# Output weight Wo of a cross-attention block: turned in row order, packed by its store to DRAM

**Profile.** One profiled execution on the slowest core, in us unless ns is written; L12 is line 12 of the kernel. 1 busy time (PEld: TensorE's weight loads), 2 busy tenths in 40 slices (PEclk: granted clock), 3 DMA queues, 4 the chain that ended last, 5 costly groups with the idle time before them and its releaser, 6 DMA issues.

```text
span 596.8 us, 9207 instructions
## 1 busy us (share of the span) xinstructions
PE 556.4 (93%) x3112; PEld 473.0 (79%) x3112; DVE 359.7 (60%) x700; ACT 263.5 (44%) x707; POOL 136.1 (23%) x199
## 2 busy tenths in 40 slices
PE   6889959999999999999999989988999999999997
PEld 6779858787897787897787888776788887888885
DVE  3587449976469976569976579986644431311112
ACT  2455536654455664455664455654432321111110
POOL 1000334540144540144540145640000000000000
PEclk8989979999999999999999999999999999999999
DMA  7945964650585660595660595671742300300001
GB/s 187 282 176 223 351 218 151 242 200 19 202 315 174 227 216 18 192 324 166 226 225 18 174 353 188 216 242 53 231 140 75 94 13 1 141 1 0 1 0 71
DMA packets 40851, 94.70 MB, mean 159 GB/s; under 512 B 6724, under 2 KB 16964, under 8 KB 38392
## 3 DMA queue, kind: packets, MB, share of 16 engines
q1 hardware_dynamic: 32056, 53.82, 27.7%
q10 hardware_dynamic: 4912, 23.60, 11.3%
q0 software_dynamic: 3856, 16.91, 8.4%
HBM read 75.32 MB, written 19.07 MB: 158 GB/s over the span
## 4 chain that ended last, share of the span: by engine, by line
PE 64%; DVE 16%; ACT 6%; issue 5%; DMA 5%; ACTq 2%; SPq 1%; DVEq 0%
PE ps_scores L965 19%; PE ps_ring L982 15%; PE ps_pt L1118 5%; PE ps_ring L1069 5%; PE ps_ring L1118 5%; PE ps_ring L1082 5%; PE ps_scores L1049 4%; DMA dq_q<-_L_ffn_gate_qweight_dram 3%; DVE oT L841 2%; DVE negmax L827 2%; ACT probs L593 2%; PE ps_pt L1057 2%; DVE oT L842 1%; PE ps_pt L982 1%; DMA x1n<-x_scratch 1%
## 5 line engine op out<-in xcount | busy, mean ns | idle before, releaser
L965 PE MATMUL ps_scores<-x2T,wgu 128*128 128x512 f32 (+1 forms) x528 | 123.6, 390 | 0.3 <-issue 0.3
L965 PEld LDWEIGHTS ps_scores<-x2T,wgu 128*128 128x128 f32 (+1 forms) x528 | 97.8, 185 | 22.6 <-issue 0.7
L464 POOL TENSOR_SCALAR probs<-probs,rsums 128x256 f32<-128x256 f32 x128 | 60.7, 486 | 125.6 <-DVE rsums L832 125.3
L982 PE MATMUL ps_ring<-hT,wqT 128*128 128x256 f32 x540 | 74.1, 290 | 15.7 <-DVE oT L842 14.6
L982 PEld LDWEIGHTS ps_ring<-hT,wqT 128*128 128x128 f32 x540 | 68.2, 193 | 21.9 <-DVE oT L842 19.0
L1082 PE MATMUL ps_ring<-woT,oT 128*128 128x512 f32 x288 | 72.4, 396 | 3.5 <-DVE kT L699 1.3
L918 DVE TENSOR_TENSOR silu<-ps_scores,silu 128x512 f32<-128x512 f32 (+1 forms) x22 | 15.2, 690 | 97.8 <-PE ps_scores L965 97.8
L1082 PEld LDWEIGHTS ps_ring<-woT,oT 128*128 128x128 f32 x288 | 52.9, 188 | 17.8 <-DVE kT L699 2.0
L485 POOL TENSOR_TENSOR dq_q<-dq_q,dq_t 128x688 f32<-128x688 f32 (+2 forms) x27 | 40.5, 1499 | 112.6 <-DVE dq_q L759 112.6
L593 ACT ACTIVATE probs<-ps_scores,negmax 128x256 f32<-128x256 f32 x128 | 58.2, 468 | 6.2 <-DVE negmax L827 6.2
L582 ACT ACTIVATE oT<-ps_ring 32x128 fp32r<-32x128 f32 x96 | 25.6, 266 | 68.4 <-PE ps_ring L1069 67.7
(11 more groups left out here) (137 smaller groups left out, 896.5 us busy)
## 6 DMA issues: line engine op xcount, KB each, us to landing
woT<-wo_scratch ACTq DMA_DIRECT2D x15, 1536.0 KB, 7.3
wo_scratch<-woT SPq DMA_DIRECT2D x4, 1536.0 KB, 7.0
wgu_scratch<-dq_q SPq DMA_DIRECT2D x16, 344.0 KB, 2.7
st_gu<-wgu_scratch SPq DMA_DIRECT2D x20, 256.0 KB, 3.4
wo_raw<-in_L_xattn_Wo_dram SPq DMA_DIRECT2D x1, 3072.0 KB, 22.7
dq_q<-_L_ffn_gate_qweight_dram SPq DMA_DIRECT2D x8, 344.0 KB, 10.4
dq_q<-in_L_ffn_up_qweight_dram SPq DMA_DIRECT2D x8, 344.0 KB, 6.0
dq_q<-_L_ffn_down_qweight_dram SPq DMA_DIRECT2D x10, 256.0 KB, 3.6
```

What stands on the lines that cost most here:

```text
L464: op = nc.gpsimd.tensor_scalar(probs[:, u % 2, h], probs[:, u % 2, h], rsums[:, u % 2, h:h + 1], 1.0, ALU.mult, ALU.mult)
L965: op = nc.tensor.matmul(ps_scores[0:w, at % 2, mat * 512:mat * 512 + 512], wgu[:, n, a, mat, c, 0:w], x2T[:, b, c, hf * 512:(hf + 1) * 512 ...
L982: op = nc.tensor.matmul(dst, stationary(a, c), moving(b, c), start=(c == 0 and n == 0), stop=(c == DC - 1 and n == len(PASSES) - 1))
```

**Timings so far.**

- device time, median of 3: 599.1 us (592.45 to 602.97)
- the profiled execution, span: 596.8 us
- PE busy: 556.4 us (93%)
- DVE, ACT, POOL busy: 60%, 44%, 23%
- mean granted TensorE clock: 0.989
- HBM read, written: 75.32 MB, 19.07 MB

**Reference program.**

```python
# x, ctx: (8, 128, 512); H, KV, HD = 16, 4, 96; Wq, Wo^T: 1536 x 512; Wk, Wv: 384 x 512
hidden = concatenate([context, layernorm(x)], axis=1)
q, k, v = latents @ Wq.T, hidden @ Wk.T, hidden @ Wv.T      # 16 query heads, 4 groups of 4 heads
out = softmax(q k^T / sqrt(96)) @ v                         # (8, 128, 16 * 96)
x = x + tanh(g_xattn[0]) * (out @ Wo.T)                     # Wo: (512, 1536)
x = x + tanh(g_ffn[0]) * ((silu(xf @ Wg) * (xf @ Wu)) @ Wd) # Wg, Wu, Wd from 4-bit blocks, INTER = 1376
```

**Patch.** Each head group of Wo is turned in natural row order: tile t holds rows 128t to 128t+127 of the group, four 128-column transposes a job instead of eight. The store to DRAM does the packing: eight DMAs for a group, each moving a run of `rows` rows of tile t to tile j of the scratch, partitions from `at`. Buffer `woT` in SBUF then no longer holds group 0 in packed form, so it is loaded back on the sync queue ahead of pair 0, behind the wait for its own stores; groups are reloaded as before. The waits count the stores and loads anew.

```diff
@@ -107,6 +107,11 @@
 ATT_JOBS = PRO_JOBS + (PAIRS - 1) * PAIR_JOBS + len(ring_jobs(pair_steps(True)))
 
 
+WO_RUNS = ((0, 0, 96, 0, 0), (0, 96, 32, 1, 0), (1, 0, 64, 1, 32), (1, 64, 64, 2, 0),
+           (2, 0, 32, 2, 64), (2, 32, 32, 0, 96), (2, 64, 32, 1, 96), (2, 96, 32, 2, 96))
+WO_SAVED = 16 * len(WO_RUNS)
+
+
 class Ring:
@@ -254,6 +259,7 @@
         wq_in = [sem(f"wq_in{kv}") for kv in range(KV)]
         small_in = sem("small_in")
         wo_stored = [sem("wo_stored0"), sem("wo_stored1")]
+        wo_saved = [sem("wo_saved0"), sem("wo_saved1")]
         wo_there = [sem("wo_there0"), sem("wo_there1")]
         x_in, ctx_in = sem("x_in"), sem("ctx_in")
         ln_stat = sem("ln_stat")
@@ -316,8 +322,12 @@
             pro = Ring(-1, PRO_STEPS)
 
             def store_wo(kv, done):
+
+
                 sp.wait_ge(ring_free, pro.done(f"o{kv * QT + QT - 1}"))
-                sp.dma_start(wo_scratch[kv], woT[kv % 2][:].bitcast(F32)).then_inc(done, 16)
+                for t, row, rows, j, at in WO_RUNS:
+                    sp.dma_start(wo_scratch[kv, at:at + rows, :, j],
+                                 woT[kv % 2][row:row + rows, :, t].bitcast(F32)).then_inc(done, 16)
 
 
             sp.wait_ge(zraw_clear, 1)
@@ -335,8 +345,10 @@
 
             store_wo(2, wo_stored[0])
             store_wo(3, wo_stored[1])
-            store_wo(0, wo_there[0])
-            store_wo(1, wo_there[1])
+            store_wo(0, wo_saved[0])
+            store_wo(1, wo_saved[1])
+            sp.wait_ge(wo_saved[0], WO_SAVED)
+            sp.dma_start(woT[0][:].bitcast(F32), wo_scratch[0]).then_inc(wo_there[0], 16)
 
             def raw_block(i, last, k):
@@ -572,7 +584,7 @@
                     elif job[0] == "o":
                         kv, j = int(job[1:]) // QT, int(job[1:]) % QT
                         if kv < 2 and j == 0:
-                            act.wait_ge(wo_stored[kv], 16)
+                            act.wait_ge(wo_stored[kv], WO_SAVED)
                         high(done, bank, woT[kv % 2][:, HIGH, j])
                     elif job[0] == "O":
@@ -614,7 +626,7 @@
                         n = int(step[1])
                         if n == 0:
                             act.wait_ge(ring_full, ring.first)
-                            act.wait_ge(wo_there[1], i * 32 + 16)
+                            act.wait_ge(wo_saved[1], WO_SAVED)
                             load_wo(1)
                         elif n in (3, 5):
                             act.wait_ge(ring_full, ring.done(f"Y{n - 2}"))
@@ -1013,13 +1025,9 @@
 
                         kv, j = int(job[1:]) // QT, int(job[1:]) % QT
                         pe.wait_ge(wo_in, 16)
+                        at = kv * GROUP * HD + j * P
                         for b in range(DC):
-
-
-                            at = (kv * GROUP + QT) * HD + j * TAIL - HD
-                            nc.tensor.transpose(bank[:, b * P:(b + 1) * P], wo_raw[:, b, at:at + P], ident[:])
-                            at = (kv * GROUP + j) * HD
-                            op = nc.tensor.transpose(bank[0:HD, b * P:(b + 1) * P], wo_raw[:, b, at:at + HD], ident[:])
+                            op = nc.tensor.transpose(bank[:, b * P:(b + 1) * P], wo_raw[:, b, at:at + P], ident[:])
                     else:
                         m = int(job[1])
                         if m < 2:
@@ -1076,7 +1084,7 @@
                     if u % 2 == 0:
 
                         kv = u // 2
-                        pe.wait_ge(wo_there[kv % 2], i * 32 + (16, 32, 32, 48)[kv])
+                        pe.wait_ge(wo_there[kv % 2], i * 32 + (16, 16, 32, 32)[kv])
                     for j in range(QT):
                         for n, (pa, pb) in enumerate(PASSES):
                             op = nc.tensor.matmul(bank, oT[:, u % 2, pa, j], woT[u // 2 % 2][:, pb, j],
```

**Forecast.** Pair 0's wait for its first raw block, late behind full DMA engines, was taken as the bound: landing at 81.1 + 4.7 + 1 - 3 = about 84 us, so 599 + 3 = 602 us, range 595 to 609.

**Effect.** Run time went up by 3.1%.

The changed kernel takes 612.76 us (median of 4, 609.56 to 616.35) against 601.04 us for the kernel before in the same measurement (592.45 to 605.86): ratio 1.0312, 95% interval 1.0254 to 1.037, so slower by 3.1%. The profiled execution took 609.56 us, its span is 607.7 us against 596.8.

The account below looks back on a forecast made before the run.

Parts of the forecast that it names:

- The stall: Pair 0: VectorE waits for the first raw block, landing at 81.1 us; TensorE nearly 7 us idle; saved transposes only lengthen it.
- The transposes: Prologue: four instead of eight a job save about 2 us in the first batch, 1 in the second, 3 in all.
- The load back of group 0: DMA queue ahead of pair 0's raw block: 1.57 MB at 313 to 342 GB/s, about 4.7 us.
- The stores: Sync queue: sixteen issues for groups 0 and 1 at 0.33 us fill 5.3 us where two filled 0.7.
- issue and small runs: Term in the sum for when pair 0's raw block lands: 1 us later.
- The other side: Stores of 2 KB runs at a fraction of the rate: raw block 12 us later or more, 613 us, chance 0.10.

**Why the prediction was wrong.**

The main cause: packing by the store replaced 4 stores of 1.5 MB by 32 of 128 to 384 KB, and these held the sync queue for 25.6 us without a gap, where the four had taken 0.33 us each. The raw 4-bit block of pair 0 is issued by the same queue behind them. It was issued 11.1 us later and landed 11.0 us later, VectorE and behind it TensorE waited for it, and the span grew by 10.9 us. With the eight stores a group put into the kernel before and nothing else changed it took 611.4 us, and with one store a group put back in the changed kernel, its halved transposes and its load back kept, 602.2 us, both beside a kernel before of 599.2 us; the change itself took 612.8 us beside a kernel before of 601.0 us. With the stores left as they are and the raw block issued ahead of them, pair 0 reached its first product with Wo at 89.6 us instead of 101.3 (90.7 before).

Point by point:

- The stall. The prediction took the wait of pair 0 for the first raw block as what sets the end, so that saved transposes would only lengthen it. That held: VectorE's wait for the block grew from 6.0 to 9.2 us, TensorE's for VectorE from 6.8 to 10.8 us, and with the raw blocks issued ahead of the stores the whole delay at pair 0 was gone, though ScalarE still waited 8.1 us for the buffers of Wo. That kernel took 607.0 us in the median all the same, beside 599.2 us. In its profiled execution, the fastest (602.6 us), what it lost it lost around the last pair; the rest is in executions without a trace and stays open.
- The transposes. They were to save about 3 us of the prologue. With whole-group stores the last one was issued at 58.4 us instead of 61.3, 2.9 us earlier, and none of it reached the end: the raw load behind them was issued only 0.6 us earlier.
- The load back of group 0. It was put at 4.7 us in the DMA engines ahead of the raw block, 3 us net. With whole-group stores the raw load took 18.6 us instead of 16.9 and landed 1.1 us later, and the first product with Wo started 0.7 us later than before, not 3. That kernel took 602.2 us, the very time that the prediction gave, but this is in part luck: 2.3 of the 3.0 us by which its span is longer than before appeared around the last pair, where the prediction had nothing. In the change itself the raw load took 16.7 us, no longer than before, though the load back stood ahead of it.
- The stores. This step failed: "Sixteen store issues for groups 0 and 1, at 0.33 us each, fill 5.3 us of the sync queue", with 1 us for "issue and small runs" in the sum. The 0.33 us is the issue of a store of 128 partitions with 12 KB each, taken over to another shape. In the packing form an issue took at least 0.59 us, and 0.80 on average (25.6 us over 32). Sixteen were counted, though groups 2 and 3 come first in the same queue: their sixteen ended only at 60.0 us, when groups 0 and 1 should have been under way, and these in turn could not be turned before the buffers were stored. So the queue was held for 25.6 us where the prediction had 5.3, and the raw load was issued 11.1 us later where the sum had at most 1.
- The other side. The prediction did name slow stores that land the raw block 12 us late, with 613 us, and gave it one chance in ten. The 11.0 us and 612.8 us measured are close to it, but its mechanism, a low rate for 2 KB runs, was not the one: stores with such runs over all 128 partitions moved at 382 GB/s. The trace of before had no row for a store of a few partitions, and the nearest row was used as if it were the price.

Why such a store is slow is settled only in part. Eight stores a group of 16 partitions with 12 KB pieces took 618.9 us and filled the DMA engines at 172 to 215 GB/s, though the first one's issue took 0.31 us. Three stores a group over all 128 partitions with 2 KB pieces moved at 382 GB/s and took 606.2 us; from the first store to the issue of the raw load they needed 18.3 us, where the change needed 27.8 and whole-group stores 16.7. So the number of stores and their few partitions weigh most, and short pieces little. Which of these two it is was not separated, as no run had many stores over all partitions. With the eight stores shared between two queues the rate rose from 253 to 292 GB/s and the busy share of the DMA engines from 0.87 to 0.95: one queue's issue pace is a limit, and the engines' own limit for such stores lies close behind. How much of the 25.6 us belongs to each stays open, and the packing stores' order among themselves was not tried.

The Trainium skill, DMA: Bandwidth & Descriptors, Rules for kernel authors, advises 128 partitions and at least 1 MiB a DMA for bandwidth. The traces agree on the partitions, with 393 to 399 GB/s for the 1.5 MB stores over 128 partitions against 253 with 128 to 384 KB over 32 to 96; the size weighed less here, as 0.5 MB stores over 128 partitions still moved at 382. The same page of the Trainium skill, Issuing engines are not separate DMA queues, says that several issuing engines save only the sequencer's time to initiate. With the stores on two queues the traces agree: the raw load was issued 27.7 us after the first store, with one queue 27.8, and ScalarE meanwhile evacuated nothing for 4 to 5 us a group.

**What to carry to other kernels.**

Before a layout change is moved into a store, price the store in its new form: how many, over how many partitions, and at what pace one queue gets through them; the issue time of a whole-tile store is no price for a slice of it. Then read what stands behind it in the same queue and which buffers wait for its completion: 48 matmuls of 0.11 to 0.21 us saved could be worth 3 us at best here, and 28 more stores cost over 10. Where many stores cannot be avoided, loads that are needed soon belong ahead of them: that alone brought pair 0 forward by 11.7 us in the trace, and the time from 3.1% to 2.1% over the kernel before. When a run lands on the forecast, look in the trace whether it lost its time where the forecast said: here the kernel at the forecast time had lost 0.7 us at pair 0 and 2.3 us around the last pair.

**What the runs showed of the hardware.**

- The busy share of the DMA engines is not their rate. At shares of 0.94 to 0.95 the whole-group stores moved 393 to 399 GB/s, at 0.87 the packing stores 253, and at 0.98 the stores of 16 full partitions 215.
- Long contiguous pieces did not rescue a store over few partitions, and short ones hardly hurt a store over all: 16 partitions of 12 KB each were slower (618.9 us) than runs of 32 to 96 partitions in 2 KB pieces (612.8 us), and 128 partitions in 2 KB pieces moved at 382 GB/s.
- The shortest issue of a store with one 12 KB piece a partition was 0.31 us over 16 partitions and 0.32 over 128; with 2 KB pieces it was 0.51 us over 128 partitions and 0.59 us over 32 to 96. With the DMA engines full, at 172 to 215 GB/s, the 0.31 us became a median of 0.86, and with a second queue issuing the same stores 0.62 became 0.97 to 0.99.
